# Channel attention on sixteen images: two of the second pair's value passes given to VectorE, and ScalarE's high passes moved to earlier slots

### What does this kernel compute?

```python
x = x + conv(_gn(x), w_qkv, temperature, w_out, b_out)

def conv(x, w_qkv, temperature, w_out, b_out):      # b=16, c=192, n=48*48, h=8, d=24
    xt = x.reshape(b, c, n).transpose(0, 2, 1)
    q, k, v = split(xt @ w_qkv, 3)
    q = q / norm over n;  k = k / norm over n;  k = k * temperature
    attn = softmax(einsum('bhpn,bhnq->bhpq', k, q))
    out = einsum('bhnp,bhpq->bhnq', v, attn)
    return (out as tokens @ w_out + b_out) as channels
```

### What was edited?

VectorE makes the values of the second pair's seventh and eighth chunks (numbers 6 and 7) as well, between and after its last three statistics passes of the first step. ScalarE no longer makes them; its high passes 6, 7 and 8 stand in slots 1, 2 and 5 in place of 2, 4 and 7, and its value pass 8 in slot 4 in place of 5. VectorE waits for the ring buffer to be free, and GpSimd waits on VectorE's count for the chunks that VectorE makes. All other pairs are as before.

```diff
 FIRST_VEC_B = {0: ["var", "gram", "wm", "v0", "v1", "z", "v2", "t2", "t0"],
-               1: ["t1", "lo", "bn", "norms", "wo", "spread", "bn", "bn", "bn"]}
+               1: ["t1", "lo", "bn", "norms", "wo", "spread", "bn", "bn", "v6", "bn", "v7"]}
...
-BY_VECTOR_1 = 3
+BY_VECTOR_1 = (0, 1, 2, 6, 7)
...
-SECOND_ACT_A = {0: ["h5"], 1: ["x6"], 2: ["h6"], 3: ["x7"], 4: ["h7"], 5: ["x8"], 6: ["exp"], 7: ["h8"], 12: ["v"], 15: ["m"]}
+SECOND_ACT_A = {0: ["h5"], 1: ["h6"], 2: ["h7"], 4: ["x8"], 5: ["h8"], 6: ["exp"], 12: ["v"], 15: ["m"]}
...
-                    if q == 1 and c < BY_VECTOR_1:
-                        pool.wait_ge(xn1_vec, c + 1)
+                    if q == 1 and c in BY_VECTOR_1:
+                        pool.wait_ge(xn1_vec, BY_VECTOR_1.index(c) + 1)
                     else:
-                        pool.wait_ge(xn_ok, (q - 1) * NC_ + c + 1 - BY_VECTOR_1)
+                        by_vector = len(BY_VECTOR_1) if q > 1 else sum(k < c for k in BY_VECTOR_1)
+                        pool.wait_ge(xn_ok, (q - 1) * NC_ + c + 1 - by_vector)
...
-                V.tensor_scalar(xn[:, c, :], xcol(1, t, g * GW, GW), rb[:, 1, 0, t:t + 1], rb[:, 1, 1, t:t + 1],
+
+                need(dve, l_ok, c + 1 - XN_RING)
+                V.tensor_scalar(xn[:, c % XN_RING, :], xcol(1, t, g * GW, GW), rb[:, 1, 0, t:t + 1], rb[:, 1, 1, t:t + 1],
...
-                        elif what in ("v0", "v1", "v2"):
+                        elif what in ("v0", "v1", "v2", "v6", "v7"):
                             second_value(int(what[1]))
```

### Where does the old version spend its time?

The page is one execution under the profiler, slowest core; times in us unless marked ns, Lnnn a source line. Parts: engine busy times, 40 slices in busy tenths (PEclk is TensorE's granted clock), DMA queues, the critical chain, the costliest instruction groups (busy, mean ns, idle before and its releaser), DMA issues.

```text
span 352.0 us, 9368 instructions
## 1 busy us (share of the span) xinstructions
PE 311.4 (88%) x3692; PEld 221.2 (63%) x3692; DVE 285.1 (81%) x705; ACT 243.9 (69%) x447; POOL 145.9 (41%) x129
## 2 busy tenths in 40 slices
PE   0148858999999999999999999999999999999895
PEld 0036636765678666866687567866687567756552
DVE  5899895896889698987899698978899685278874
ACT  1088589758986699759986799759976898740300
POOL 0069679305860178215750387016840586002000
PEclk9999987999999999999999999999999999999999
DMA  7999920005995289815993499627981574016876
GB/s 234 358 313 252 239 72 3 3 2 171 317 313 145 91 251 336 267 47 175 312 331 83 135 290 294 217 102 196 345 286 44 160 233 135 3 47 169 282 225 221
DMA packets 30828, 67.75 MB, mean 192 GB/s; under 512 B 5504, under 2 KB 12096, under 8 KB 30784
## 3 DMA queue, kind: packets, MB, share of 16 engines
q1 hardware_dynamic: 30544, 66.56, 61.0%
q10 hardware_dynamic: 240, 0.59, 0.7%
HBM read 29.38 MB, written 28.31 MB: 164 GB/s over the span
## 4 chain that ended last, share of the span: by engine, by line
issue 35%; POOL 19%; PE 17%; DVE 15%; ACT 8%; SPq 2%; DMA 2%; ACTq 0%; POOLq 0%; DVEq 0%
POOL l_sb L502 14%; PE u_ps L1014 6%; PE g_ps L1014 5%; DVE bnst L798 4%; ACT h_sb L574 3%; PE s_ps L1014 3%; POOL r L519 2%; ACT xn L565 2%; DMA wo<-in_L_conv_w_out_dram 2%; POOL grs L508 2%; DVE s_ps L854 2%; ACT tok L612 1%; DVE lg L852 1%; DVE x_sb L937 1%; PE u_ps L1065 1%
## 5 line engine op out<-in xcount | busy, mean ns | idle before, releaser
L502 POOL TENSOR_TENSOR l_sb<-xn,h_sb 128x768 f16<-128x768 f32 x63 | 102.9, 1652 | 48.8 <-ACT h_sb L574 48.7
L937 DVE SCALAR_TENSOR_TENSOR x_sb<-u_ps,bias,x_sb 128x384 f32<-128x384 f32 x144 | 84.0, 612 | 16.7 <-PE u_ps L1014 16.0
L1014 PE MATMUL g_ps<-tok 128*128 128x64 f16 (+1 forms) x864 | 86.2, 240 | 6.3 <-ACT tok L612 5.8
L1014 PEld LDWEIGHTS g_ps<-tok 128*128 128x128 f16 x864 | 57.1, 99 | 30.1 <-ACT tok L612 9.6
L612 ACT COPY tok<-u_ps 128x384 f32<-128x384 f32 x144 | 64.6, 481 | 15.5 <-PE u_ps L1068 14.5
L1014 PE MATMUL u_ps<-h_sb,ml 128*128 128x384 f16 (+1 forms) x336 | 72.7, 326 | 0.0
L798 DVE BATCH_NORM_STATS2 bnst<-x_sb 128x6 f32<-128x384 f32 x144 | 70.2, 543 | 2.8 <-DMA x_sb<-in_x_dram 2.8
L565 ACT ACTIVATE xn<-x_sb,rb 128x768 f32<-128x768 f32 x60 | 59.5, 1023 | 16.3 <-POOL rb L514 14.0
L574 ACT ACTIVATE h_sb<-x_sb,rb 128x768 f16<-128x768 f32 x63 | 64.1, 1032 | 0.4 <-POOL rb L514 0.4
L1065 PE MATMUL u_ps<-id,h_sb 128*128 128x128 f16 x288 | 49.1, 224 | 7.0 <-DVE l_sb L778 6.2
L1066 PE MATMUL u_ps<-id,l_sb 128*128 128x128 f16 x288 | 49.2, 224 | 0.0
(11 more groups left out here) (149 smaller groups left out, 525.2 us busy)
## 6 DMA issues: line engine op xcount, KB each, us to landing
x_sb<-in_x_dram SPq DMA_DIRECT2D x48, 384.0 KB, 5.6
out_dram<-x_sb SPq DMA_DIRECT2D x48, 384.0 KB, 3.1
out_dram<-x_sb SPq DMA_DIRECT2D x48, 192.0 KB, 3.1
x_sb<-in_x_dram SPq DMA_DIRECT2D x45, 192.0 KB, 4.9
hl<-h_sb SPq DMA_DIRECT2D x48, 96.0 KB, 3.3
hl<-l_sb SPq DMA_DIRECT2D x48, 96.0 KB, 3.4
x_sb<-in_x_dram ACTq DMA_DIRECT2D x3, 192.0 KB, 4.4
w<-in_L_conv_w_qkv_dram SPq DMA_DIRECT2D x1, 288.0 KB, 7.3
```

The costliest lines, as they stand in the source:

```text
L502: nc.gpsimd.tensor_tensor(l_sb[:, par, t, cols], xn[:, c % XN_RING, :], h_sb[:, par, t, cols], ALU.subtract).then_inc(l_ok, 1)
L937: V.scalar_tensor_tensor(out=xs, in0=block_ps(n), scalar=bias[:, t:t + 1], in1=xs, op0=ALU.add, op1=ALU.add).then_inc(out_ok, 1)
L1014: return nc.tensor.matmul(dst, lhs, rhs, start=start, stop=stop, skip_group_check=True)
```

### How long did it take before?

| | before |
|---|---|
| time, median of 3 | 354.87 us |
| the profiled execution: time, span | 353.76 us, 352.0 us |
| mean granted TensorE clock | 0.989 |
| TensorE busy | 311.4 us (88%) |
| VectorE busy | 285.1 us (81%) |
| ScalarE busy | 243.9 us (69%) |
| GpSimd busy | 145.9 us (41%) |
| DMA, share of 16 engines (main queue) | 61.0% |

### Did it help?

New time over old: 0.9973, so close to no change.

| | before | after |
|---|---|---|
| time, median of 20 runs each | 354.88 us (354.02 to 356.82) | 353.70 us (353.07 to 355.17) |
| ratio after / before | | 0.9973, 95% interval 0.9960 to 0.9986 |
| the profiled execution's span | 352.0 us | 351.8 us |
| VectorE busy | 285.1 us | 287.1 us |
| ScalarE busy | 243.9 us | 242.4 us |

The kernel is faster by 0.27%, about 1.0 us (0.0014 to 0.0040 of 354.88 us is 0.5 to 1.4 us). It was predicted at 354.3 us, between 353.8 and 355.0; at its middle the ratio says faster by more than 0.2%, and a gain of just 0.2% lies within the interval too. The single median of 353.70 us lies just under the range; the ratio times the 354.87 us from which the sum started is 353.9 us.

What follows compares the result with a forecast made beforehand. The prediction took ScalarE to set the pace in the second pair's token slots, with VectorE's 0.68 us wait capping the gain. It summed 354.87 - 0.68 + 0.1 to about 354.3 us, range 353.8 to 355.0.

Steps and rivals of the forecast that it cites:

- That the exponential would not move: Second pair, ScalarE: the exponential keeps its start, needing VectorE's softmax steps; ScalarE idles before 62.75 us and saves 0.93 us behind.
- That the last low part is late because of the last high pass, and TensorE waits for it: Second pair: GpSimd forms the last low part only after the high pass, 64.42 to 66.07 us; TensorE's thirteenth slot waits.
- That TensorE would catch up by 0.9 us until the value products: Second pair, behind the exponential: TensorE gains about 0.9 us by the value products.
- That VectorE's wait of 0.68 us caps the gain: VectorE waited 0.68 us for ScalarE's copies of the value products, so at most 0.68 us reaches the next statistics.
- That most of VectorE's two passes would fit into its pause, at a loss of 0.1 us: Two VectorE passes of 0.68 us enter a 2.73 us pause; most fits beside busy GpSimd, losing 0.1 us.
- The rival, softmax 0.7 us late: Both VectorE passes stretch to 1.74 us, delaying softmax 0.7 us and GpSimd's sixth low part; about 355.1 us, no own chance.
- The sum: Whole kernel: 354.87 us less 0.68 us of VectorE's wait plus 0.1 us loss.
- The total: Whole kernel: about 354.3 us, range 353.8 to 355.0; later pairs only start earlier by the same amount.
- The likeliest outcome named: Whole kernel: change within 0.2%, chance 0.47; faster by over 0.2% had 0.38, slower by over 0.2% had 0.15.

### Why was the prediction right, and which terms were off?

The main cause: ScalarE's last high pass of the second pair no longer stands behind the exponential of the softmax. There it stood ahead of token copies that TensorE waits for, which cost 0.50 us, and it also held back GpSimd's last low part, for which TensorE's thirteenth slot of transposes waited 0.22 us more. With the pass moved forward the value products (the value weights times the attention, from which the folded weights are made) were copied 0.73 us earlier, and VectorE no longer waits 0.68 us for them. The stretch from GpSimd's power pass for the second pair to that for the third, called the stage, became 36.45 - 35.72 = 0.73 us shorter in the traces. The runs gave 0.5 to 1.4 us, 1.0 us at the middle. Times of events below are counted from the stage's start.

- **That the exponential would not move** and the gain would arise behind it: right, but the reason given was not. It stood at 19.84 us before and at 19.89 us after. The reason was that no engine's work ahead of TensorE's flip (the transposition that starts the softmax) gets shorter, yet ScalarE's does, since value passes that stood ahead of it went to VectorE. With both value passes taken off ScalarE and the other passes left in their old slots, TensorE came so early that it waited 0.85 us ahead of the flip for GpSimd's low part of the sixth chunk. That low part holds the exponential; ScalarE idled 1.74 us ahead of it, and the stage was 36.45 us, nothing gained.
- **That the last low part is late because of the last high pass, and TensorE waits for it**: right. It is a wait of 0.22 us ahead of the thirteenth slot's transposes before the change and none with it. (The prediction calls the high pass that of the eighth chunk; it is number 8, the ninth.)
- **That TensorE would catch up by 0.9 us until the value products**: the direction was right, the size too large. Their first copy came 0.73 us earlier (25.11 to 24.38 us). The 0.93 us of the high pass is not saved whole, since TensorE then runs at its own pace of 0.78 us a slot.
- **That VectorE's wait of 0.68 us caps the gain**: right in kind, a little too small in size. VectorE's low parts of the value products followed without a wait. One more statistics pass of 0.47 us ahead of them lengthened the changed kernel's stage by 0.41 us and that of the kernel before by nothing, so VectorE sets the pace there after the change and did not before. But the products are only just early enough: the first copy ended at about 24.86 us (24.38 us and 0.48 us for one), some 0.1 us before VectorE used it at 24.97 us. With one value pass moved in place of two, VectorE still waited 0.18 us and the stage gained 0.48 us.
- **That most of VectorE's two passes would fit into its pause, at a loss of 0.1 us**: right. They took 0.85 and 1.53 us in place of 0.68 us each, and left 0.59 us of the pause of 2.73 us. The loss came through GpSimd, whose pass behind was held up, so that the sixth low part ended at 16.54 us in place of 16.22 us. TensorE's transposes ahead of the flip followed at 16.69 us, before at 16.59 us, and the softmax began at 17.55 us, before at 17.46 us. The rival, softmax 0.7 us late, did not come about. By the prediction's own sum it would have ended at 354.87 - 0.68 + 0.7 = 354.9 us, not at 355.1 us.
- **The sum**: 0.68 - 0.1 = 0.58 us was forecast, the stage shows 0.73 us. On VectorE the measured parts are these. The wait of 0.68 us went. Another 0.08 us went ahead of the low parts and 0.09 us behind them, because these steps now follow each other without small gaps (the pair of low parts took 1.00 us, before 1.05 us). The loss was 0.12 us when VectorE's statistics ahead of the low parts began (23.13 against 23.01 us). So 0.68 + 0.08 + 0.09 - 0.12 = 0.73 us, and the term that was too small is that of the wait, by 0.17 us of gaps that closed with it.
- **The total**: the forecast of 354.3 us lies 0.6 us above the median of 353.70 us. Of this 0.15 us is the stage. That later pairs only start earlier by the same amount was right: from the third pair's power pass to the last the traces show 193.30 and 193.28 us. The rest, about 0.45 us, is not found in the traces. It is of the size by which equal work differs from run to run: a kernel with one pass more on VectorE and an unchanged stage had a median 0.62 us under that of the kernel before. That the rest is chance of this kind is inferred, not shown, and the range would have been missed by the single median of 353.70 us. The likeliest outcome named was a change within 0.2% (0.47, against 0.38 for faster by more); the measured 0.27% is beyond it, with an interval from 0.14 to 0.40% that leaves both open.
- **The order alone** would have been a loss. With the high pass ahead of the exponential but no value pass moved, the exponential came 0.95 us later, and the stage was 36.66 us, 0.21 us longer. Both halves of the change are needed, and neither has a part of the gain for itself.

### What carries over to other kernels?

Taking work off a busy engine gains nothing by itself when its next step waits for another engine: the freed time must be used to bring forward what stands behind that step. Before the sum, look for the next engine's idle time at the place where the gain arrives; the wait in its row (0.68 us here) is about the gain's cap (0.73 us arrived), and what is left of it after the change tells who sets the pace now. A pass can hold up an engine in two ways, through what stands behind it on its own engine and through a third engine that needs its output; here these were the token copies (0.50 us) and the last low part (0.22 us). For gains of some tenths of a microsecond compare one stage between two fixed events in the traces, and keep the totals for the verdict.

### What did the runs show of the hardware?

A value pass of VectorE (f32 from SBUF to SBUF, 128x768) takes 0.68 us while GpSimd is idle. Issued during a GpSimd subtraction it took 0.85 and 1.53 us with the change, 1.98 us with one value pass moved, and 1.74 us in the kernel before; it took longest where the subtraction had just begun. GpSimd pays too. Its passes of 1.64 us became 1.96 us when one of these passes ran into their start. GpSimd's rows over two passes each show it in the changed kernel: the passes from 56.43 us took 3.56 us together, the second of them delayed, and the passes from 58.03 us took 3.88 us, both of them delayed.

```profile
56.43 3.56 POOL L503 TENSOR_TENSOR l_sb<-xn,h_sb 128x768 f16<-128x768 f32 x2
```

```profile
58.03 3.88 POOL L503 TENSOR_TENSOR l_sb<-xn,h_sb 128x768 f16<-128x768 f32 x2
```

The statistics pass between the two value passes took 0.55 us as elsewhere. The Trainium skill, page "SBUF — State Buffer", section "Who interferes with whom", says that VectorE and GpSimd share one pair of ports as an exclusive lock, that operations like `tensor_scalar` can take it, and that whoever issues second blocks. The lengths of VectorE's passes agree: in the changed kernel both ended 0.42 us after the subtraction beside them (58.49 against 58.07 us, and 60.41 against 59.99 us), whatever their start. By the section the holder keeps the ports for its whole instruction; GpSimd lost 0.32 us for each, less than the 0.68 us that such a pass takes alone, and spans on GpSimd are rough, so how the two numbers fit together stays open.

Two things moved the spans of these traces apart from the edits. The weights took from 7.27 to 8.49 us to land at the start, and the second pair's power pass stood between 42.91 and 43.92 us, in all seven traces 26.1 us after they had landed. With one trace of each kernel it is not shown that the edits have no part in this. And with both passes off and the old slots VectorE waited for the input of a later pair, which lengthened that pair's stage to 39.51 us, where the kernel before took 38.65 us:

```profile
107.33 1.02 DVE L801 BATCH_NORM_STATS2 bnst<-x_sb 128x6 f32<-128x384 f32 x2 [0.72 <-DMA x_sb<-in_x_dram]
```

The trace of the order alone has such a wait of 0.60 us one pair later; the other five have none in these two stages.
